# Cross attention of a perceiver block: the order of work changed from one step at a time to two

## The diff under test

The 16 steps become eight rounds of two. TensorE's order in a round is: both scores, all chunks of the round (four or five, two in the last), both transposes, both value products. The skew of one and two steps is gone: a round's chunks stand between its own scores and transposes. Scores and transposes of a step now share banks 0 and 1 (even steps) or 2 and 3 (odd steps). The masked scores, their extremes and reciprocals have four buffers instead of two, and the probabilities two for each tile and batch parity. Of a step's two transposed tiles VectorE copies one and ScalarE the other (in the last round ScalarE copies all four), and VectorE scales the probabilities of the last two steps instead of the last one. The output projection uses banks 4 and 0 instead of 0 and 1; its first half now waits for the next to last chunk's copy and the last round's transposes stand behind it. The new order of chunks keeps their number.

```diff
@@ -71,7 +71,8 @@
     PRO_BANK = (0, 1, 2, 3, 6, 7)
     LAT_BANK = (1, 4)
     TURN_BANK = (2, 3, 6, 7)
-    SMALL_STEP = 3
+    SMALL_ROUND = 1
+    OUT_BANK = (4, 0)
     PRO = len(PRO_BANK)
 
 
@@ -99,23 +100,16 @@
 
     PROJ = [("k", "lat", g) for g in range(QUADS)] + [("k", 0, 0), ("k", 0, 1)]
     AHEAD = len(PROJ)
+    ROUNDS = STEPS // 2
     FILL = (
-        (("k", 0, 2), ("k", 0, 3), ("v", "lat", (0, 0))),
-        (("v", 0, (0, 0)), ("v", 0, (1, 0))),
-        (("v", "lat", (0, 1)), ("v", 0, (0, 1))),
-        (("k", 1, 0), ("v", 0, (1, 1))),
-        (("k", 1, 1), ("k", 1, 2)),
-        (("v", 1, (0, 0)), ("v", 1, (1, 0))),
-        (("k", 1, 3), ("v", 1, (0, 1))),
-        (("k", 2, 0), ("v", 1, (1, 1))),
-        (("k", 2, 1), ("k", 2, 2)),
-        (("v", "lat", (1, 0)), ("v", 2, (0, 0)), ("v", 2, (1, 0))),
-        (("k", 2, 3), ("v", 2, (0, 1))),
-        (("k", 3, 0), ("v", "lat", (1, 1)), ("v", 2, (1, 1))),
-        (("k", 3, 1), ("k", 3, 2)),
-        (("v", 3, (0, 0)), ("v", 3, (1, 0))),
-        (("k", 3, 3), ("v", 3, (0, 1))),
-        (("v", 3, (1, 1)),),
+        (("k", 0, 2), ("k", 0, 3), ("v", "lat", (0, 0)), ("v", 0, (0, 0)), ("v", 0, (1, 0))),
+        (("k", 1, 0), ("k", 1, 1), ("v", "lat", (0, 1)), ("v", 0, (0, 1)), ("v", 0, (1, 1))),
+        (("k", 1, 2), ("k", 1, 3), ("v", 1, (0, 0)), ("v", 1, (1, 0))),
+        (("k", 2, 0), ("k", 2, 1), ("v", 1, (0, 1)), ("v", 1, (1, 1))),
+        (("k", 2, 2), ("k", 2, 3), ("v", "lat", (1, 0)), ("v", 2, (0, 0)), ("v", 2, (1, 0))),
+        (("k", 3, 0), ("k", 3, 1), ("v", "lat", (1, 1)), ("v", 2, (0, 1)), ("v", 2, (1, 1))),
+        (("k", 3, 2), ("k", 3, 3), ("v", 3, (0, 0)), ("v", 3, (1, 0))),
+        (("v", 3, (0, 1)), ("v", 3, (1, 1))),
     )
...
-                p_sb = sb("p_sb", [P, 2, 2, WIDE])
...
+                s_sb = sb("s_sb", [P, 4, KEYS])
+                p_sb = sb("p_sb", [P, 2, 2, 2, WIDE])
                 pT = sb("pT", [P, 2, 2, 3, P])
...
                                        ALU.mult, ALU.add).then_inc(mask_ready, 1)
                 high_keys(2)
                 high_keys(3)
-                for q in range(STEPS - 1):
+                for q in range(STEPS - 2):
                     b = q // QUADS
                     for j in range(2):
                         pool.wait_ge(recip_ready, 2 * q + j + 1)
-                        here = p_sb[:, b % 2, j, data_cols(b)]
-                        pool.tensor_scalar(here, here, rrec[:, j:j + 1], None, ALU.mult).then_inc(p_scaled, 1)
+                        here = p_sb[:, q % 2, b % 2, j, data_cols(b)]
+                        n = 2 * (q % 2) + j
+                        pool.tensor_scalar(here, here, rrec[:, n:n + 1], None, ALU.mult).then_inc(p_scaled, 1)
@@ -695,7 +692,7 @@
 
             def output_projection(tt, pairs=range(HP)):
                 for hp in pairs:
-                    last = pe.matmul(bank[tt][:, 0:D], attnT[:, hp, tt * P:(tt + 1) * P], Wout[:, hp, :],
+                    last = pe.matmul(bank[OUT_BANK[tt]][:, 0:D], attnT[:, hp, tt * P:(tt + 1) * P], Wout[:, hp, :],
                                      start=(hp == 0), stop=(hp == HP - 1))
@@ -753,13 +750,16 @@
                     pe.wait_ge(k_evac, nth("k", at_proj("k", b, i) + 1))
                     if q == 0:
                         pe.wait_ge(pro_act, PRO)
+                    elif q == 1:
+                        pe.wait_ge(xt_affine, 3)
                     else:
-                        pe.wait_ge(s_evac, 2 * q)
+                        pe.wait_ge(t_evac, q - 1)
+                        pe.wait_ge(t_evac_odd, q - 1)
                     for side in range(2):
                         hp = 2 * i + side
                         for j in range(2):
                             rows, to = slice(j * DH, (j + 1) * DH), slice(side * L, (side + 1) * L)
-                            last = pe.matmul(bank[j][to, 0:KEYS], qT[rows, hp, b * L:(b + 1) * L], kT[rows, hp, key_cols(b)],
+                            last = pe.matmul(bank[2 * (q % 2) + j][to, 0:KEYS], qT[rows, hp, b * L:(b + 1) * L], kT[rows, hp, key_cols(b)],
                                              start=True, stop=True)
                             if side == 1:
                                 last.then_inc(s_done, 1)
@@ -768,21 +768,20 @@
                     b = q // QUADS
                     if q == 0:
                         pe.wait_ge(pad_ready, 1)
-                        pe.wait_ge(xt_affine, 2)
                     for j in range(2):
                         pe.wait_ge(p_scaled, 2 * q + j + 1)
-                        wait(pe, t_evac, 2 * (q - 1) + j + 1)
                         for k in range(3):
-                            last = pe.transpose(bank[2 + j][:, k * P:(k + 1) * P], p_sb[:, b % 2, j, k * P:(k + 1) * P], ident[:])
+                            last = pe.transpose(bank[2 * (q % 2) + j][:, k * P:(k + 1) * P], p_sb[:, q % 2, b % 2, j, k * P:(k + 1) * P], ident[:])
                         last.then_inc(t_done, 1)
 
                 def attend(q):
                     b, i = q // QUADS, q % QUADS
-                    pe.wait_ge(t_evac, 2 * q + 2)
+                    pe.wait_ge(t_evac, q + 1)
+                    pe.wait_ge(t_evac_odd, q + 1)
                     pe.wait_ge(v_evac, max(nth("v", at_proj("v", "lat", (b // 2, i // 2)) + 1),
                                            nth("v", at_proj("v", b, (ST - 1, i // 2)) + 1)))
                     if q == 0:
-                        pe.wait_ge(xt_affine, 3)
+                        pe.wait_ge(xt_affine, B)
@@ -804,27 +803,31 @@
                 for n in range(QUADS, AHEAD):
                     project(n)
                 n = AHEAD
-                for q in range(STEPS):
-                    scores(q)
-                    if q >= 1:
-                        turn_probs(q - 1)
-                    if q >= 2:
-                        attend(q - 2)
-                    if q == SMALL_STEP:
+                for m in range(ROUNDS):
+                    scores(2 * m)
+                    scores(2 * m + 1)
+                    for _ in FILL[m]:
+                        project(n)
+                        n += 1
+                    if m == SMALL_ROUND:
                         pe.wait_ge(xt_affine, B)
                         turn_small()
-                    for _ in FILL[q]:
-                        project(n)
-                        n += 1
+                    if m < ROUNDS - 1:
+                        turn_probs(2 * m)
+                        turn_probs(2 * m + 1)
+                        attend(2 * m)
+                        attend(2 * m + 1)
                 pe.wait_ge(ld_wout, 16)
                 pe.wait_ge(attn_ready, 2)
-                pe.wait_ge(s_evac, 2 * STEPS)
+                pe.wait_ge(v_evac, nth("v", len(PROJ) - 1))
                 output_projection(0, range(HP // 2))
+                turn_probs(STEPS - 2)
                 turn_probs(STEPS - 1)
                 attend(STEPS - 2)
                 attend(STEPS - 1)
                 output_projection(0, range(HP // 2, HP))
                 pe.wait_ge(attn_ready, B)
+                pe.wait_ge(t_evac, STEPS - 1)
                 output_projection(1)
 
             def full_path():
@@ -1327,9 +1330,9 @@
                     b = q // QUADS
                     for j in range(2):
                         act.wait_ge(s_evac, 2 * q + j + 1)
-                        wait(act, t_done, 2 * (q - 1) + j + 1)
+                        wait(act, t_done, 2 * (q - 1))
                         n = 2 * (q % 2) + j
-                        act.activation(p_sb[:, b % 2, j, data_cols(b)], s_sb[:, j, :], ACT.Exp, bias=nmax_s[:, j:j + 1], scale=-1.0,
+                        act.activation(p_sb[:, q % 2, b % 2, j, data_cols(b)], s_sb[:, n, :], ACT.Exp, bias=nmax_s[:, n:n + 1], scale=-1.0,
                                        accum_out=rsum[:, n:n + 1]).then_inc(p_ready, 1)
 
@@ -1345,21 +1348,26 @@
                 for n in range(QUADS, AHEAD):
                     read_keys(n)
                 n = AHEAD
-                for q in range(STEPS):
-                    exponentials(q)
-                    if q > QUADS and q % QUADS == 2:
-                        read_attended(q // QUADS - 1)
-                    if q == SMALL_STEP:
-                        read_small()
-                    for fill in FILL[q]:
+                def read_turned(q, j):
+                    wait(act, pv_done, q - 1)
+                    act.wait_ge(t_done, 2 * q + j + 1)
+                    act.activation(pT[:, q % 2, j, :, :], bank[2 * (q % 2) + j][:, 0:WIDE].rearrange("p (k n) -> p k n", n=P),
+                                   ACT.Copy).then_inc(t_evac_odd if j else t_evac, 1)
+
+                for m in range(ROUNDS):
+                    exponentials(2 * m)
+                    exponentials(2 * m + 1)
+                    for fill in FILL[m]:
                         if fill[0] == "k":
                             read_keys(n)
```

(62 more changed lines are left out.)

## The program it belongs to

```python
def _L0_xattn_ref(x, latents, mask, g1, b1, g2, b2, Wq, Wkv, Wout):
    xn = layer_norm(x, g1, b1)
    ln_lat = layer_norm(latents, g2, b2)
    q = ln_lat @ Wq
    kv = jnp.concatenate([xn, ln_lat], axis=1) @ Wkv
    k, v = jnp.split(kv, 2, axis=-1)
    ...
    weight = jnp.einsum('bhld,bhnd->bhln', q * scale, k * scale)
    full_mask = jnp.concatenate([mask, jnp.ones((b, l), dtype=bool)], axis=1)
    weight = jnp.where(full_mask[:, None, None, :], weight, neg)
    weight = jax.nn.softmax(weight.astype(jnp.float32), axis=-1).astype(q.dtype)
    out = jnp.einsum('bhln,bhnd->bhld', weight, v)
    out = out.transpose(0, 2, 1, 3).reshape(b, l, heads * dim_head)
    return out @ Wout

x = x + _L0_xattn_ref(ctx_1024, _layernorm(x, axis=-1), mask_BxS2_bk0, ...)
```

## The kernel as it stood

| | |
|---|---|
| median of 3 executions | 241.93 us (241.66 to 242.39) |
| the profiled execution's own time | 241.59 us |
| its span | 239.8 us |
| TensorE products (PE) busy | 232.7 us, 97% |
| weight loads (PEld) busy | 197.4 us, 82% |
| VectorE, ScalarE, GpSimd busy | 130.8, 114.8, 58.7 us |
| granted TensorE clock | 0.999 |
| chain that ended last | PE 95%, DMA 1%, issue 1%, DVE 1% |
| 27 to 118 us: PE, PEld, DVE, ACT, POOL busy | 90.99, 70.39, 46.45, 31.06, 32.18 us |
| mean of one in 27 to 118 us: L1658, L1680, L1322 | 551, 692, 596 ns |

### Its profile

How to read it: one execution, slowest core, us unless ns; L and a number is a source line. 1 busy time by engine, 2 the same in 40 slices (tenths; PEclk the granted TensorE clock), 3 DMA queues, 4 the chain that set the end, 5 groups by cost and what they waited for, 6 DMA issues and landing times.

```text
span 239.8 us, 5239 instructions
## 1 busy us (share of the span) xinstructions
PE 232.7 (97%) x2032; PEld 197.4 (82%) x2032; DVE 130.8 (55%) x348; ACT 114.8 (48%) x262; POOL 58.7 (24%) x94
## 2 busy tenths in 40 slices
PE   7999999999999999999989999999999999999993
PEld 6899876787778777877865397999999999999992
DVE  3798655446543645356135652322547766858573
ACT  1459732332433233332224231765852869878670
POOL 1667445333344242441040001512200000000000
PEclk9999999999999999999999999999999999999999
DMA  5986000000000000009942514280037477988501
GB/s 132 353 289 209 0 1 3 3 0 0 3 3 0 4 0 3 0 0 183 351 111 73 178 28 150 46 300 8 3 107 241 163 260 281 327 287 273 168 0 48
DMA packets 20863, 27.51 MB, mean 115 GB/s; under 512 B 5464, under 2 KB 16480, under 8 KB 20832
## 3 DMA queue, kind: packets, MB, share of 16 engines
q1 hardware_dynamic: 20480, 26.88, 34.8%
q10 hardware_dynamic: 352, 0.22, 0.3%
HBM read 26.84 MB, written 0.26 MB: 113 GB/s over the span
## 4 chain that ended last, share of the span: by engine, by line
PE 95%; DMA 1%; issue 1%; DVE 1%; POOL 0%; DVEq 0%; SPq 0%; ACT 0%
PE bank L738 13%; PE bank L747 12%; PE bank L1121 11%; PE bank L1197 6%; PE bank L797 6%; PE bank L776 5%; PE bank L762 5%; PE bank L964 3%; PE bank L1062 3%; PE bank L1089 3%; PE bank L679 3%; PE bank L698 3%; PE bank L1096 3%; PE bank L1069 3%; PE bank L1203 3%; PE bank L1051 2%
## 5 line engine op out<-in xcount | busy, mean ns | idle before, releaser
L586 POOL TENSOR_SCALAR p_sb<-p_sb,rrec 128x320 f32<-128x320 f32 x30 | 32.2, 1084 | 49.8 <-DVE rrec L1665 49.8
L1332 ACT ACTIVATE p_sb<-s_sb,nmax_s 128x320 f32<-128x320 f32 x32 | 17.7, 555 | 40.1 <-DVE nmax_s L1651 40.1
L1121 PE MATMUL bank<-xg,eW 128*128 128x128 f32 x224 | 26.2, 275 | 0.0
L1121 PEld LDWEIGHTS bank<-xg,eW 128*128 128x128 f32 x224 | 25.6, 192 | 0.3 <-issue 0.3
L1680 DVE COPY v_ctx<-bank 128x512 f32<-128x512 f32 x16 | 11.1, 692 | 21.9 <-PE bank L747 21.9
L1651 DVE CUSTOM_DVE_ANT_0 s_sb<-bank,neg_mask 128x320 f32<-128x320 f32 x32 | 14.4, 488 | 10.4 <-PE bank L762 10.3
L1508 ACT ACTIVATE hT<-bank,vec_cols 128x128 f32<-128x128 f32 x56 | 17.8, 365 | 3.1 <-PE bank L1121 1.6
L1948 DVE TENSOR_TENSOR eW_low<-eW,eW_high 128x2048 fp32r<-128x2048 f32 x7 | 16.0, 2291 | 4.6 <-ACT eW_high L1514 4.6
L738 PE MATMUL bank<-xT_high,Wk_high 128*128 128x256 f32 x80 | 17.7, 302 | 0.0
L1322 ACT ACTIVATE kT<-bank 128x512 f32<-128x512 f32 x16 | 9.6, 602 | 14.8 <-PE bank L738 14.8
L776 PEld LDWEIGHTS bank<-ident,p_sb 128*128 128x128 f32 x96 | 10.3, 140 | 7.5 <-issue 7.4
(11 more groups left out here) (244 smaller groups left out, 485.1 us busy)
## 6 DMA issues: line engine op xcount, KB each, us to landing
eW<-in_L_ffn_W SPq DMA_DIRECT2D x16, 1024.0 KB, 5.7
aW<-in_L_attn_W SPq DMA_DIRECT2D x2, 1024.0 KB, 7.2
Wq<-in_L_xattn_Wq SPq DMA_DIRECT2D x2, 512.0 KB, 6.2
Wk<-in_L_xattn_Wkv SPq DMA_DIRECT2D x2, 512.0 KB, 7.4
keys<-in_ctx SPq DMA_DIRECT2D x4, 256.0 KB, 3.2
Wv<-in_L_xattn_Wkv SPq DMA_DIRECT2D x1, 1024.0 KB, 6.6
Wout<-in_L_xattn_Wout SPq DMA_DIRECT2D x1, 1024.0 KB, 8.6
aWV<-in_L_attn_W_V SPq DMA_DIRECT2D x2, 512.0 KB, 5.9
```

Of the source, the lines that this page charges most:

```text
L586: pool.tensor_scalar(here, here, rrec[:, j:j + 1], None, ALU.mult).then_inc(p_scaled, 1)
L1121: last = pe.matmul(bank[f % 4][:, 0:tokens], eW1[k][:, d, f * P:(f + 1) * P], tokens_in[:, d, :], start=(d == 0), stop=(d == DT - 1))
L1332: act.activation(p_sb[:, b % 2, j, data_cols(b)], s_sb[:, j, :], ACT.Exp, bias=nmax_s[:, j:j + 1], scale=-1.0, accum_out=rsum[:, n:n + 1]) ...
```

## Timing with the edit

Run time went down by 1.5%.

The kernel after took 238.25 us (237.94 to 238.46), the one before 241.8 us in the same comparison: a ratio of 0.9853 with a 95% interval of 0.9819 to 0.9887, 3.55 us faster.

What follows compares the result with a forecast made beforehand. TensorE, busy 97% from 27 to 117 us, was taken to bound the time. Savings of 3.8 us against 2.5 us of added waits gave -1.3 us: 240.5 us, range 238.4 to 242.7 us.

Steps and rivals of the forecast that it cites:

- TensorE bounds the stretch, and half the switches go.: From 27 to 117 us TensorE, busy 97%, sets the time; half the switches between kinds of product go, upper bound about 6 us.
- 0.5 us a pair, 3.8 us in all.: Each pair of steps saves 0.1 us on values, 0.15 transposes, 0.25 scores; seven or eight pairs save about 3.8 us.
- 1.6 us given back: Key copies behind four exponentials delay each round's third chunk, 0.1 us a round, 1.2 in all; transposed blocks' copies cost 0.4.
- The last round waits 0.9 us for VectorE.: In the two-chunk last round VectorE copies the first chunk after four reciprocals and scalings; the output projection waits about 0.9 us.
- Copies shared with ScalarE hide behind the second transposes.: In each round, copies of the transposed blocks, shared with ScalarE, just hide behind the second transposes, at 0.4 us.
- Nothing outside the stretch moves.: Outside 27 to 117 us no gain or loss was counted; only TensorE's order and waits it adds could move the end.
- The case for a slower kernel, 243.5 us.: Key copy misses the third chunk by 0.5 us every round, copies stall value products 0.2 us: 243.5 us; slower 0.20.

## Looking back

### Why the forecast had the right sign and too small a size

The change made the kernel 3.55 us faster (241.8 to 238.25 us), where 1.3 us had been forecast. Two causes carry it.

**Main cause: fewer changes between tile shapes on TensorE.** TensorE's products waited for no other engine in the cross attention of the kernel before, so only their order could move the end. Scores are 64x64 tiles, transposes and the chunks of key and value projections 128x128, value products 128x64. In the old order (scores, transposes, value products, chunks) two steps had eight changes of shape; in the new one (both scores, chunks, both transposes, both value products) they have three. Pairing alone would leave four; one more went because the chunks now stand next to the transposes. No run tells these two apart. In ten steps with the same chunks, from the scores of step 4 to those of step 14, 56.30 us became 53.19 us, 0.62 us for each pair of steps. By the rounded rows of the chain of work that ended last, a pair of scores gave 0.16 us of it, transposes 0.31, value products 0.08 less 0.03 of waiting, chunks 0.12. With one chunk put back between the two scores a round of five chunks took 0.28 us longer; where a round had four chunks it took 0.52 or 0.53 us longer, as TensorE then also waited for the scaled probabilities. With a chunk put between the two transposes six transposes stayed at 0.66 us: what they save comes from no longer standing behind the scores (0.81 us there), not from standing together. The Trainium skill, in TensorEngine Tiling (Array Packing), Key Properties, says that changing the tiling mode, not just the tile, drains TensorE. By that rule each change left out is a drain saved; the trace agrees in part, with weight loads idle for 0.49 us behind the scores 8 times instead of 15 and with no stop of this kind ahead of the scores, where there were 12 before; the change from value products to scores shows no such stop.

**Second cause, not foreseen: loads that no longer run over the end of the stage.** The change moves the last key chunk forward, and the self attention's weights are loaded once that chunk is done: from 98.77 us instead of 107.69 us. Before, with the DMA engines at a share of 1.02 and 0.84 from 116 to 120 us (0.04 from 120 to 122 us), TensorE stood for 1.16 us behind the output projection, from 122.36 us on, with no wait shown; after, with a share of 0.06 and less in the 4 us ahead, 0.03 us. Moving only that chunk in the old kernel closed the gap and gave 1.4 us (240.42 us, ratio 0.9942). Delaying only the loads in the new kernel opened it to 2.64 us, followed by about 4 us at a granted clock of 0.61 and 0.53, and took nearly the whole gain away (241.57 us; 239.57 and 240.03 us in the two of ten executions whose mean clock was 0.997 or more). At this place TensorE leaves one arm of a branch for common code. The Trainium skill, in Runtime: NRT & Kernel Launch, Instruction fetch mechanics, says that a taken branch whose target is outside the window already fetched makes execution wait for a fetch by DMA. The trace agrees, as far as it lists packets marked as instruction: two of 16 KB (queue q8) land shortly before this place in each of the eight profiles. In the four profiles with a gap the first of them began 1.6 to 3.4 us before the output projection ended, and both were under way at once; in the four without a gap it began 4.2 to 5.0 us before, and the second followed the first. In all eight TensorE went on 1.5 to 2.2 us after the last of them had landed (before: 121.35 and 123.52 us; after: 118.49 and 120.19 us). So it is shown that moving the loads opens and closes the gap, and the packets speak for the fetch as what TensorE waits for; but they do not name their engine, and no run changes the fetch alone. The loads are not the only thing that sets it: the new kernel with VectorE copying both tiles had 0.78 us there, and the late pair of packets, with the DMA share at 0.10 and less from 118 us on, in one profile. What made the fetch late there stays open.

Step by step, as forecast:

- *TensorE bounds the stretch, and half the switches go.* Right that TensorE bounds it; of the changes of shape more than half went, three of eight staying for each pair of steps.
- *0.5 us a pair, 3.8 us in all.* Somewhat low, with 0.62 us a pair measured net of waits, and wrong in its parts: the scores gave 0.16 us, not 0.25; the transposes 0.31, not 0.15, since both sets leave the scores' neighbourhood, not one; the chunks' 0.12 was left out.
- *1.6 us given back: 1.2 us because key copies come too late for the third chunk of a round, 0.4 us to the copies of the transposed blocks.* This step failed. From step 4 to step 14 TensorE waited 0.03 us a round for those copies and never for a key copy. The forecast had found that the key copy and the third chunk's start "meet almost exactly" and still charged a loss for it; in the trace the copy came in time. Round 0 alone had a stop of 0.27 us for a key copy. The net of the rounds was 3.9 us (3.11, and 0.76 in steps 0 to 3 once the work that the new order moves into them, a key chunk, six transposes and the value products of two steps, is taken off with 4.04 us by the old kernel's rows), where 2.2 had been forecast. Without this charge the forecast's own sum gives 2.9 us, or 239.0 us, still inside its range; what takes the measured time below the range as well is the gap behind the output projection.
- *The last round waits 0.9 us for VectorE.* Right: 1.03 us ahead of the output projection, and 0.99 us in the stretch.
- *Copies shared with ScalarE hide behind the second transposes.* Right, and needed: with VectorE alone copying, a round took 0.64 us longer and the kernel 242.66 us, 0.3% above before. The share without the pairing gave nothing (242.14 us, ratio 1.003).
- *Nothing outside the stretch moves.* Assumed without a word, and wrong by 1.1 us in the profiles and 1.4 us by the experiment. The idle 1.16 us stood in the profile before.
- *The case for a slower kernel, 243.5 us.* It did not come: it needed the key copy 0.5 us late in every round. Its own terms (5 us against 3.8, and 0.9 for the last round) add up to about 244.0 us; nothing else rests on that figure.

The two profiles add up: 0.68 us later at the first scores (the context rows landed about 1 us later; the first scores lay between 26.35 and 27.29 us in eight profiles, whatever the kernel), -0.76 to step 4, -3.11 to step 14, +0.99 in the last round, -1.13 in the gap, -0.17 behind it: -3.50 us of span. The main cause alone, last round included, is 2.9 us by this sum; by the medians, against the old kernel with its last key chunk moved up (240.42 us), it is 2.2 us. The two differ by 0.7 us, less than the spread of the start between profiles; no run shows that this is the reason.

### What to carry to other kernels

On an engine that is never idle, count the changes of tile shape in its order and price each from the profile (here 0.15 us for six transposes behind scores against six behind chunks); group products of one shape, and then check that each chain of small operations still fits behind what is left, sharing copies between engines where it does not. When a change moves work that a load waits for, look at what the load will overlap at its new time, above all at a branch or a stage's end: 0.6% of the time hung on that here. Where two latencies meet almost exactly in the rows, a loss in every round is a guess: here it was nearly nothing, so it belongs in the range and not in the sum.

### What the runs showed of the hardware

- Pairing two sets of 64x64 scores took 1.24 us against twice 0.70; a chunk following 64x64 tiles stopped the weight loads for 0.49 us.
- TensorE's gap behind the output projection was 0.03 us with the weights' loads finished early, 1.16 and 1.28 us with them running until about 120 us, and 2.64 us with them moved there in the new kernel; once it was 0.78 us with the DMA engines nearly idle. In eight profiles it went on 1.5 to 2.2 us after the last of two 16 KB packets marked as instruction had landed. After the longest the granted clock fell to 0.61 and 0.53 and 32 products of L961 took 3.38 instead of 2.14 us; in that kernel the time spread from 239.57 to 243.39 us.
